# Window attention and deformable convolution: clipped distances on ScalarE, relative bias added by TensorE

## The diff under test

ScalarE forms max(0, 1 - d) from the distances d in place (`clip`), where VectorE formed min(0, d - 1). The product of the two hats has the same value, as both signs change. The clip of the horizontal distances stands between the fourth and the fifth `distances`, that of the vertical ones behind the eighth. TensorE starts each of the two score banks with a matmul of the identity and the relative bias, and the scores accumulate on it; VectorE's addition falls away, and its maximum and subtraction read PSUM.

```diff
+                def clip(to, ready):
+                    act.drain()
+                    act.activation(to[0:HR], to[0:HR], ACT.Relu, bias=1.0, scale=-1.0).then_inc(ready, 1)
...
                     if rows and k == 10:
-                        for r in range(6):
+                        for r in range(4):
+                            distances(r)
+                        clip(hx, hx_ready)
+                        for r in range(4, 6):
                             distances(r)
                     if rows and k == 11:
                         for r in range(6, 8):
                             distances(r)
+                        clip(hy, tall_ready)
...
             def scores(n):
                 dve.wait_ge(dots_mm, n + 1)
-                dve.tensor_tensor(s_sb[:, :, :].rearrange("p (b h) q -> p b (h q)", b=NB),
-                                  ps[:, SB0:SB0 + 2, :].rearrange("p a (b k) -> p (a b) k", b=2),
-                                  w("rel").unsqueeze(1).broadcast_to([P, NB, HEADS * QK]), ALU.add)
-                dve.drain()
-                dve.tensor_reduce(mx[:, :], s_sb[:, :, :], AX_X, ALU.max)
-                dve.drain()
-                dve.tensor_tensor(s_sb[:, :, :], s_sb[:, :, :], mx[:, :].unsqueeze(2).broadcast_to([P, NS, QK]),
+                dots = ps[:, SB0:SB0 + 2, :].rearrange("p a (n q) -> p (a n) q", q=QK)
+                dve.tensor_reduce(mx[:, :], dots, AX_X, ALU.max)
+                dve.drain()
+                dve.tensor_tensor(s_sb[:, :, :], dots, mx[:, :].unsqueeze(2).broadcast_to([P, NS, QK]),
                                   ALU.subtract).then_inc(s_ready, 1)
...
-                def wide_hats():
-                    dve.wait_ge(d_ready, (n + 1) * (2 * NB) + NB)
-                    dve.tensor_scalar(hx[0:HR], hx[0:HR], -1.0, 0.0, ALU.add, ALU.min).then_inc(hx_ready, 1)
                 def tall_hats():
-                    dve.wait_ge(d_ready, (n + 2) * (2 * NB))
-                    dve.tensor_scalar(hy[0:HR], hy[0:HR], -1.0, 0.0, ALU.add, ALU.min)
-                    dve.drain()
+                    dve.wait_ge(tall_ready, n + 2)
...
-                    if rows and k == 10:
-                        wide_hats()
...
             def dots(n, first=False):
-                pe.wait_ge(kblk_ready, n + 1)
                 if not first:
                     pe.wait_ge(pt_ev, n)
+                    pe.sem_inc(pe_turn, 1)
+                for pair in range(2):
+                    pe.matmul(ps[:, SB0 + pair, :].rearrange("p (b k) -> p b k", b=2), c("ident"),
+                              w("rel").unsqueeze(1).broadcast_to([P, 2, HEADS * QK]), start=True, stop=False)
+                pe.wait_ge(kblk_ready, n + 1)
                 pe.sem_inc(pe_turn, 1)
...
-                                             qs[k, hp * QK:(hp + 1) * QK], kblk[k, hp], start=True, stop=True)
+                                             qs[k, hp * QK:(hp + 1) * QK], kblk[k, hp], start=False,
+                                             stop=(hp == 1))
```

More of the change, by code:

```diff
@@ L250, in program @@
         cof_mm, off_ev, pos_ready = sem("cof_mm"), sem("off_ev"), sem("pos_ready")
-        rows_mm, d_ready, hx_ready, hy_ready = (sem(n) for n in ("rows_mm", "d_ready", "hx_ready", "hy_ready"))
+        rows_mm, d_ready, hx_ready, tall_ready, hy_ready = (
+            sem(n) for n in ("rows_mm", "d_ready", "hx_ready", "tall_ready", "hy_ready"))
         tiles_ready, pat_mm, pat_ev = (sem(n) for n in ("tiles_ready", "pat_mm", "pat_ev"))
```

## The program it belongs to

```python
# layer 1: kw, vw are keys and values sampled at shifted places; windows of 8x8, 4 heads
dots = jnp.einsum('wnqd,wnkd->wnqk', q, kw) * SCALE
dots = dots + rel_bias[_REL_IDX].transpose(2, 0, 1)[None]
attn = softmax(dots, axis=-1)
out = jnp.einsum('wnqk,wnkd->wnqd', attn, vw)
...
# layer 2: each tap samples x bilinearly at an offset place, times a mask
val = v00*(1-wy)*(1-wx) + v01*(1-wy)*wx + v10*wy*(1-wx) + v11*wy*wx
out = einsum('bckhw,ock->bohw', val * mask, w) + b
```

## The kernel as it stood

| | |
|---|---|
| median of 3 runs | 6988.11 us (6981.9 to 7016.78) |
| profiled execution, own time | 6991.6 us |
| its span | 6989.8 us |
| TensorE matmul busy | 4721.6 us (68%) |
| TensorE weight load busy | 2608.2 us (37%) |
| VectorE busy | 4301.6 us (62%) |
| ScalarE busy | 2603.1 us (37%) |
| GpSimd busy | 4401.5 us (63%) |
| chain that ended last, by engine | PE 39%, DVE 17%, POOL 11%, DMA 9%, issue 9%, DVEq 6%, ACT 5% |

### Its profile

How to read it: one execution, slowest core, us unless ns; L and a number is a source line. 1 busy time by engine, 2 the same in 40 slices (tenths; PEclk the granted TensorE clock), 3 DMA queues, 4 the chain that set the end, 5 groups by cost and what they waited for, 6 DMA issues and landing times.

```text
span 6989.8 us, 154319 instructions
## 1 busy us (share of the span) xinstructions
PE 4721.6 (68%) x62060; PEld 2608.2 (37%) x62061; DVE 4301.6 (62%) x5672; ACT 2603.1 (37%) x4591; POOL 4401.5 (63%) x4258
## 2 busy tenths in 40 slices
PE   2344358887888788878887888788888878882100
PEld 1222234444444344444443444444444444442000
DVE  2554457776777777777776777777777763332121
ACT  1111124443444444444443444444444443331001
POOL 1777777777777777777777777777777730000520
PEclk8566569997999799989997999799989988875555
DMA  3122122212221222122212221222121110003126
GB/s 92 31 56 58 31 61 57 62 40 63 55 63 40 63 55 63 40 62 54 64 40 61 53 59 44 63 52 59 44 52 37 38 30 13 6 5 144 44 88 219
DMA packets 331931, 394.83 MB, mean 56 GB/s; under 512 B 78072, under 2 KB 213624, under 8 KB 328824
## 3 DMA queue, kind: packets, MB, share of 16 engines
q1 hardware_dynamic: 195576, 241.20, 11.8%
q0 software_dynamic: 135680, 143.93, 9.6%
HBM read 231.15 MB, written 152.11 MB: 55 GB/s over the span
## 4 chain that ended last, share of the span: by engine, by line
PE 39%; DVE 17%; POOL 11%; DMA 9%; issue 9%; DVEq 6%; ACT 5%; SPq 3%; PEldq 1%; ACTq 0%; PEld 0%; POOLq 0%
PE ps L1380 11%; POOL big L523 9%; PE ps L1391 6%; PE ps L1400 4%; PE ps L1414 4%; DMA big<-offs_dram 3%; PE ps L1264 3%; PE ps L1294 2%; DVEq L954 2%; SPq L374 2%; POOL big L544 2%; PE ps L1425 2%; DVE big L982 2%; PE ps L1366 2%; ACT big L653 2%
## 5 line engine op out<-in xcount | busy, mean ns | idle before, releaser
L523 POOL DMA_INDIRECT big<-kv_table,big x4096 | 4251.2, 1038 | 1423.2 <-issue 1238.6
L1380 PE MATMUL ps<-big,cst 32*64 32x256 f32 x18432 | 983.5, 435 | 359.5 <-ACT big L653 161.2
L982 DVE TENSOR_TENSOR big<-big,ps 128x512 f32<-128x512 f32 x1152 | 723.0, 683 | 724.8 <-PE ps L1380 722.6
L653 ACT ACTIVATE big<-ps 128x512 f32<-128x512 f32 x1152 | 604.0, 596 | 1107.7 <-PE ps L1380 1107.4
L1380 PEld LDWEIGHTS ps<-big,cst 32*64 32x64 f32 x18432 | 524.8, 148 | 944.3 <-issue 885.2
L1391 PE MATMUL ps<-big,wgt 128*128 128x512 f32 x1152 | 719.5, 715 | 0.0
L604 ACT ACTIVATE big<-big 128x1024 f32<-128x1024 f32 x256 | 270.6, 1057 | 912.7 <-DVE big L947 912.5
L1400 PE MATMUL ps<-big,wgt 128*128 128x512 f32 x1152 | 543.0, 619 | 30.4 <-DVE gm L823 22.3
L917 DVE TENSOR_TENSOR big<-big 128x1024 f32<-128x1024 f32 x256 | 314.2, 1227 | 352.4 <-DMA big<-kv_table,big 330.1
L1414 PE MATMUL ps<-big 64*32 64x144 f32 x16384 | 397.1, 324 | 137.7 <-DVE big L991 60.2
L1304 PE MATMUL ps<-cst,big 128*128 128x128 f32 x2048 | 322.1, 309 | 220.8 <-ACT big L604 220.8
(11 more groups left out here) (151 smaller groups left out, 6511.4 us busy)
## 6 DMA issues: line engine op xcount, KB each, us to landing
kv_table<-big SPq DMA_DIRECT2D x64, 1024.0 KB
big<-kv_table,big POOLq DMA_INDIRECT x4096
xn_dram<-big SPq DMA_DIRECT2D x8, 2112.0 KB
y_dram<-big SPq DMA_DIRECT2D x65, 256.0 KB, 2.1
big<-x SPq DMA_DIRECT2D x8, 2048.0 KB
big<-x SPq DMA_DIRECT2D x64, 256.0 KB
x_dram<-big SPq DMA_DIRECT2D x64, 256.0 KB
x_table<-big SPq DMA_DIRECT2D x16, 1024.0 KB, 4.1
```

The lines of the kernel that those rows point to most:

```text
L523: pool.indirect_dma_start(gat[:, n % GB, s, :], None, kv_entries[m % 2], bass.IndirectOffsetOnAxis(ap=idx[:, j * NS + s:j * NS + s + 1], a ...
L653: act.activation(wide[:, r], ps[:, bank["wide", e * KG + r], :], ACT.Copy).then_inc(wide_ev, 1)
L982: dve.tensor_tensor(samp.rearrange("p (b m k) s -> p m b k s", b=NB, m=KG)[:, r, b:b + 2, k], wide[:, r].rearrange("p (b s) -> p b s", b=2 ...
L1380: ins = pe.matmul(ps[a * 64:(a + 1) * 64, bank[name, e * KG + r], b * NQ * PP:(b + 1) * NQ * PP] .rearrange("p (q s) -> p q s", s=PP), c(n ...
```

## A guess before measuring

The prediction took TensorE to bind a middle quad's first two pairs and VectorE's addition the third; +98 us for 24 middle quads, +10 to +20 for lighter ones, less 25 to 35 in the first image, net about +80: 7,065 us (6,950 to 7,180).

## On the chip

Run time went up by 3.5%.

The changed kernel takes 7242.34 us (median of 4 runs, 7239.48 to 7245.87) against 6994.81 us for the kernel before, run beside it (median of 4). The ratio is 1.0349, with a 95% interval of 1.0325 to 1.0374: 3.5% slower, in the direction that was forecast, and beyond the range of 6,950 to 7,180 us.

What follows compares the result with a forecast made beforehand.

Steps and rivals of the forecast that it cites:

- The price of a pair: On TensorE, ahead of the scores: two bias matmuls of 128x512 per pair, 0.91 us each, 1.8 us together.
- First, second and third pair of a middle quad: Bias matmuls on TensorE's chain: +1.8 us each in first and second pair; third +1.8 - 1.3 = +0.5 us.
- The fourth pair: In a middle quad, the last clip ends about when line 1012 did, so the two effects cancel: 0 us.
- The lighter quads: 32 lighter quads beside the middle ones, less bound by TensorE: +10 to +20 us together.
- The clips: On ScalarE behind the same distances: two clips of 96x2048, about 2 us each, 0.8 more than on VectorE.
- The first image: Gathers bind here; with the subtraction reading PSUM they may shorten and give back 25 to 35 us.
- The way in which it would have ended faster: Bias matmuls fall into TensorE's idle time, leaving only VectorE's saving: about 6,850 us; chance of faster 0.25.

## Afterwards

### Why the prediction had the direction right and the size too small

**The main cause.** The bias matmuls sit in TensorE's order directly ahead of the scores, in a kernel whose chain of waits runs through TensorE more than through any other engine (39% of the span before the change). Left out of the changed kernel they take 299 us with them (7242.3 to 6943.7 us); moving the bias alone, with the clips left on VectorE, made the kernel 2.9% slower (7193.4 us); issuing them twice added another 365 us. TensorE's idle time is real, 15 of 86 us in a middle quad, but it lies at other places of the quad, and an engine that works in order can't fill it from here.

**Where the forecast fell short.** It reckoned with 80 us more, and 247.5 were measured. By the two profiles, about 103 us of the difference lie in the lighter quads (those that prepare nothing for the next image), 38 in the 24 middle quads (those that do), 17 in the last quads and 7 in the first image.

**The price of a pair: right.** The forecast took 1.8 us for two matmuls of 128x512, from five convolution taps of that shape. The chain shows 1.72 to 1.92 us at a granted clock of 1.00. The Trainium skill's page "FP8 and Floating Point Precision", section "TensorE Precision Notes", gives a true FP32 matmul four passes through the array; 4 x 512 columns at 2.4 GHz would be an estimated 0.85 us for one. The trace agrees: 1.72 us for two.

**First, second and third pair of a middle quad: right, though the first was not measured by itself.** Forecast were +1.8, +1.8 and +0.5 us. In the first two, line 1288's 1.72 us went in front of scores that were already on the chain. In the third, VectorE's addition of 1.23 us went off the chain and the matmuls came on. On average over the 24 middle quads, from scores to scores, the second pair became 1.7 us longer; the third became 1.7 us longer ahead of its scores and 1.1 shorter behind them, so +0.6. The first and the fourth, which these marks don't part, became 3.4 us longer together.

**The fourth pair: forecast 0, measured +1.7 us on average.** This step failed. The forecast reckoned that the last clip of the distances would end when VectorE's had, so that gains and losses cancel. Before the change VectorE set the pace here, with first clip, addition, maximum, subtraction and second clip in a row. The chain of the kernel before (start us, us, engine and line; the two DVEq rows are waits for the end of the addition, line 941, and of the second clip, line 1012):

```profile
3331.36 2.40 ACT big L672 x4
...
3333.78 1.23 DVE big L1007
3335.01 1.13 DVEq L944
...
3336.21 1.22 DVE mx L945
...
3337.50 1.23 DVE big L947
3338.73 1.13 DVEq L1013
...
3339.94 0.69 DVE big L1016
```

The change takes three of these five off VectorE, but then TensorE sets the pace: the last rows of distances stand in its order behind this pair's bias, scores and sums, which the forecast overlooked. So the 1.9 us of bias delayed rows, distances, clip and product in turn. In the quad shown, the first product of the hats started 8.58 us behind the first distances before the change and 10.75 with it; the means of the 24 middle quads are 9.73 and 11.46 us, and 9.00 with the bias matmuls left out of the changed kernel. With the last rows issued ahead of the bias, the clip left the chain and the kernel took 7189.4 us, 53 us less. The 24 middle quads lost 136.5 us together, 98 were forecast. In 10 of them the granted clock was between 0.54 and 0.66 during the fourth pair's two matmuls, and these took 2.9 to 3.7 us from the first's start to the last's end instead of 2.0.

**The lighter quads: forecast +10 to +20 us for 32, measured +118.** This step failed too, and it is the largest miss. The forecast called them less bound by TensorE because TensorE has less work there. The chain of the kernel before, through a lighter quad of the last image, would have told otherwise (start us, us, engine and line):

```profile
5345.16 1.02 PE ps L1294 x16
...
5363.78 1.02 PE ps L1294 x16
...
5381.01 1.07 PE ps L1294 x16
...
5382.10 1.23 DVE big L941
...
5395.09 2.40 ACT big L672 x4
...
5397.51 1.23 DVE big L1007
```

It is the pattern of the middle quad: the first two pairs stay on TensorE, the third goes through VectorE's addition. After the change the chain has the matmuls in each pair; by time, the third pair of one lighter quad, then the fourth, first and second of the next:

```profile
5504.86 1.92 PE ps L1288 x4
...
5521.84 1.92 PE ps L1288 x4
...
5528.19 1.92 ACT big L679
...
5547.78 1.72 PE ps L1288 x4
...
5568.12 1.72 PE ps L1288 x4
```

The quad that holds the last four of these rows went from 78.7 to 82.1 us. Over all lighter quads, by their place in the image, line 1288 holds on average 3.2 to 7.3 us of the chain, in the middle quads 7.3 to 7.9. Only one lighter quad of each image became shorter, by 2.5 us on average; a DMA of offsets holds 27 us of its chain before and 25 after. Less busy time on an engine does not take it off the chain: who ends the waits has to be looked up in each kind of stretch.

**The clips: forecast about 2 us each and no loss.** One takes 1.91 us, as forecast from shorter ScalarE rows. Moved alone they cost 0.7% (7036.8 us, 43 above the kernel before beside it). The forecast left out the seven last quads, which have no attention and so no addition to save: in the profiles they went from 429.8 to 445.9 us with the clips alone, and to 447.0 with the whole change. There the first clip stands in ScalarE's order between the fourth and the fifth distance, where VectorE's had run beside them, and the first product starts 8.71 us behind the first distances, before 6.19. With the clips alone another 26 us lie in the 24 lighter quads of six images, and the last image's eight became 9.5 us shorter; why was not followed.

**The first image: forecast 25 to 35 us back, measured 22.7.** There the gathers that GpSimd issues set the pace, and they did become shorter. In the profiles of the four other kernels in which the subtraction reads PSUM it is 11 to 18 us, so this gain was forecast somewhat too large. In the middle of the run shorter gathers bring nothing: GpSimd then waits longer for VectorE to free its buffers, 467.7 us from 1500 to 5500 us, before the change 38.0.

**The way in which it would have ended faster**, matmuls that fall into TensorE's idle time and about 6,850 us, did not come about: without any bias matmuls the kernel took 6943.7 us, so that even work at no cost would not have reached it.

### What to carry to other kernels

Moving work from one engine to another is paid at the place where it lands in the other's order, not out of its average idle time: put a row of the right shape in front of the instruction that it will precede, and follow the chain from there, through whatever stands behind it in the same queue. Do this once for each kind of stretch, the light ones too. An elementwise addition of 128x1024 that costs VectorE 1.23 us costs TensorE 1.7 us or more as an FP32 identity matmul, so by these numbers it can pay only where TensorE is the engine that waits at that very point; no run here shows such a place.

### What the runs showed of the hardware

**A subtraction that reads PSUM lets the gathers pass.** The timeline of the kernel before, GpSimd's gathers beside VectorE's maximum and subtraction (start us, us, engine, line, operation):

```profile
3384.51 1.22 DVE L945 TENSOR_REDUCE mx<-big 128x16 f32<-128x1024 f32 x1
3384.67 0.94 POOL L523 DMA_INDIRECT big<-kv_table,big  x1 [0.30 <-issue]
3385.81 1.23 DVE L947 TENSOR_TENSOR big<-big,mx 128x1024 f32<-128x1024 f32 x1
3385.91 1.94 POOL L523 DMA_INDIRECT big<-kv_table,big  x1 [0.30 <-issue]
```

And of the kernel after, beside the subtraction that has one operand in PSUM:

```profile
3401.93 0.94 POOL L524 DMA_INDIRECT big<-kv_table,big  x1 [0.30 <-issue]
3402.27 1.22 DVE L954 TENSOR_TENSOR big<-ps,mx 128x1024 f32<-128x1024 f32 x1
3403.18 0.95 POOL L524 DMA_INDIRECT big<-kv_table,big  x1 [0.30 <-issue]
```

The gather that starts beside an operation with both operands in SBUF takes 1.94 us; those beside a PSUM operand or a reduction take 0.94 to 0.95. Of the gathers that start while the subtraction runs, 234 in either profile, the mean went from 1.53 to 0.94 us. Over the run the 4096 gathers take 3993.5 us, before 4251.2; with the clips alone moved off VectorE they take 4138.3, with the bias alone 4102.5. The Trainium skill's page "SBUF — State Buffer", section "Who interferes with whom", says that a VectorE instruction with two SBUF inputs contends with a GpSimd instruction that reads SBUF, and one with at most one such input, outside VectorE's two-port modes, does not. The trace agrees: 1.53 us on average beside the one, 0.94 beside the other.

**Reading PSUM costs VectorE no more than SBUF** at this shape: the maximum takes 1224 ns on average from PSUM and 1220 from SBUF, the subtraction 1225 with one operand in PSUM and 1228 with both in SBUF.

**More work on TensorE did not lower its mean clock**: the mean granted clock rose from 0.816 to 0.832. Yet in the kernel with the last rows issued ahead of the bias, the same two matmuls took 1.92 us at a granted clock of 1.00 and 3.60 at 0.53, a quad apart.
